# Layer 0 gathers each edge's row once, in edge order, through a table in device memory; the products and the placing matmuls are dealt out among their neighbours

## The chip, the cores and the metric

The kernel runs on one core of one Trainium2 chip. The metric is the device time of one execution in microseconds (us). The kernel before takes 4049.6 us, the median of three runs (4048.25 to 4054.19).

## The reference

A graph with 6,250 nodes of 64 features and 206,250 edges, sorted by `dst`; 6,250 of the edges are self loops. Each edge also has 32 features. Two layers run over the same edges:

```python
h = relu(layernorm(x))
# layer 0: a message per edge, averaged over the edges of a destination
z = concat(h[src], edge_attr)                  # 206250 x 96
m = relu(z @ W1 + b1) @ W2 + b2
h_new = segment_sum(m, dst) / max(deg, 1)
x = x + gamma * layernorm(h_new + h) + beta
# layer 1: four-head attention along the edges
h = relu(layernorm(x))
q, k, v = h[src] @ Wq, h[dst] @ Wk, h[dst] @ Wv     # 4 heads of 16
w = exp(clip(sum(q * k, per head), -10, 10))
x = x + segment_sum(w * v, src) / (segment_sum(w, src) + 1e-8)
```

## The kernel before

`prepare` computes h and the table A = h @ W1[:64] + b1 (one row of 64 float32 values, 256 bytes, per node), and writes it to device memory (`a_table`). So an edge's value before the relu is A[src] + edge_attr @ W1[64:], and W2 is applied after the sum over the edges.

`layer0` goes over 49 windows, one for each tile of 128 destination nodes. A window is a fixed stretch of 4,480 edges (35 columns of 128) that covers all edges of its tile; its start is a number computed on the chip (`window_starts`, a multiple of 32). A tile has 4,224 edges on average, so windows of neighbouring tiles overlap: 49 windows x 35 columns = 1,715 columns, where all edges are 1,612 columns. In a window:

- SyncE (SP) loads the edges' ids (L329, L330) and, with four transfers, the edges' features in four shifted copies (L334).
- GpSimd (POOL) gathers the rows A[src] with 35 indirect transfers of 128 rows each (L349), into one of two buffers. It takes them up as soon as the buffer of two windows ago is free. A wait for each of four chunks of a window lets TensorE start before all rows are there.
- VectorE (DVE) decodes the ids (L486 to L495), writes one-hot rows of the source tile of each edge (`bin_onehots`, L501, 5 instructions), the one-hot rows of the destination (`scatter`, L506, 35 instructions), and then the products `bin_places` (L511, 10 instructions in a row), which hold each edge's place in its bin's columns. After TensorE has counted, DVE takes the rank of each edge (L517 to L521) and writes one-hot rows of the rank (L523, 35 instructions).
- TensorE (PE) counts (L411), ranks (L419 to L422), and then places: 35 matmuls of `bin_places` by the rank's one-hot rows (L429). Their result is what layer 1 takes as its list of edges; ScalarE (ACT) copies it (L376) and writes it to device memory. Then nine groups of up to four columns follow: PE sums the edge part and the gathered part (L439, L443), ACT takes the relu (L387) and a small column beside it (L388), DVE splits the result in three bf16 parts (L530, L532), and PE adds the group to the sums of the tile with the `scatter` rows (L453). PE issues group g+1's sums ahead of group g's add. At the end DVE keeps the tile's row (L536).

The order on every engine is the order of the code; engines wait for each other by semaphores. In the part of PE's program that the change touches, placing stands ahead of the groups:

```python
for k in range(WT):                                   # L429
    last = pe.matmul(ppl[:, :], OHv[:, k, ...], RK[:, k, :], start=(k == 0), stop=(k == WT - 1))
last.then_inc(s_pl, 1)
```

The stages behind layer 0 (a short check that all edges were covered, `nodes`, `layer1`, `finish`) are not touched.

Of the kernel before, what the change touches and what calls it, by code (L numbers as in the profile page):

```python
# [11 lines left out]
ds = bass.ds  # L12
# [26 lines left out]
GCH = ((0, 2), (2, 4), (4, 6), (6, 9))  # L39
MW = F + 2  # L40
assert sum(RC) == WT and NT % 2 == 1

W = F + HEADS
# [20 lines left out]
def gnn(nc, x, src, dst, sampled, edge, w1, b1, w2, b2, gamma, beta, wq, wk, wv, out, stop=99):  # L65
    atable = nc.dram_tensor("a_table", [TABLE, F], F32).ap()
    parts_table = nc.dram_tensor("qkv_table", [NG * P, 9 * F], BF16).ap()
    id_rows = nc.dram_tensor("id_rows", [UNITS, 2 * UB * P], BF16).ap()
    with ExitStack() as keep:
# [30 lines left out]
        layer0(nc, t, src, dst, edge, atable, id_rows)  # L100
# [25 lines left out]
def prepare(nc, t, x, sampled, w1, b1, w2, b2, gamma, beta, wq, wk, wv, atable):  # L126
    with ExitStack() as ctx:
# [7 lines left out]
        st0 = sb("starts_f32", [1, NT])  # L135
        hT = sb("hT", [F + 1, 2, QT * P])
# [24 lines left out]
        def _(pool):  # L161
# [5 lines left out]
            pool.memset(t["eps"][:, :], LN_EPS).then_inc(s_iota, 1)  # L167

# [29 lines left out]
        def _(v):  # L198
# [11 lines left out]
            v.wait_ge(s_iota, 5)  # L210
# [17 lines left out]
            link(v.tensor_scalar(t["starts"][:, :], st0[:, :], float(STRIDE), None, ALU.mult))  # L228
# [44 lines left out]
def layer0(nc, t, src, dst, edge, atable, id_rows):  # L273
    with ExitStack() as ctx:
# [5 lines left out]
        G = [sb(f"gathered{n}", [P, WT * F]) for n in range(2)]  # L280
# [29 lines left out]
        s_g = [[sem(f"rows_in{n}_{c}") for c in range(len(GCH))] for n in range(2)]  # L310
# [8 lines left out]

        @block.sync  # L320
        def _(sp):
            for n in range(NT):
                s = n % 2
                start = sp.value_load(t["starts"][0:1, n:n + 1], min_val=0, max_val=N_EDGES)
                if n >= 2:
                    sp.wait_ge(s_dec, n - 1)
                    for c in range(len(GCH)):
                        sp.wait_ge(s_g[s][c], 16 * (n // 2) * (min(GCH[c][1] * QT, WT) - GCH[c][0] * QT))
# [4 lines left out]
                for q in range(QT):  # L333
                    sp.dma_start(eT[s][FE * q:FE * q + FE, :], edge[:, ds(start + q, WIN)]).then_inc(s_et[s], 16)  # L334
            for n in range(2):
                sp.wait_ge(s_id[n], 32 * ((NT + 1 - n) // 2))
                sp.wait_ge(s_et[n], 64 * ((NT + 1 - n) // 2))

        @block.gpsimd
        def _(pool):  # L340
            def gather(n, s, half):
                pool.wait_ge(s_id[s], half * 32 + 32)
                apart(pool, t)
                if not (isinstance(n, int) and n < 2):
                    pool.wait_ge(s_pre, n * NGR - NGR)
                    apart(pool, t)
                for c, (a, b) in enumerate(GCH):
                    for k in range(a * QT, min(b * QT, WT)):
                        pool.indirect_dma_start(G[s][:, k * F:k * F + F], None, atable,  # L349
                                                bass.IndirectOffsetOnAxis(ids[s][:, 0, k:k + 1], 0)).then_inc(s_g[s][c], 16)  # L350

            gather(0, 0, 0)
            gather(1, 1, 0)
            gather(2, 0, 1)
            with pool.Fori(0, (NT - 3) // 2) as o:
                gather(o * 2 + 3, 1, o + 1)
                gather(o * 2 + 4, 0, o + 2)
            for s in range(2):
                for c, (a, b) in enumerate(GCH):
                    pool.wait_ge(s_g[s][c], 16 * ((NT + 1 - s) // 2) * (min(b * QT, WT) - a * QT))  # L360

        @block.scalar
        def _(act):
# [26 lines left out]
            def window(n, s):  # L390
                counts(n)
                placed(n)
                for g in range(NGR):
                    relu(n, s, g)

# [8 lines left out]
        def _(pe):  # L404
            def bring(n, s):
# [19 lines left out]
                pe.wait_ge(s_rdy, n + 1)  # L425
                if not first:
                    pe.wait_ge(s_row, n)
                for k in range(WT):
# [784 lines left out]
```

## Time and profile before

| | |
|---|---|
| median of three runs | 4049.6 us |
| profiled execution | 4047.9 us |
| its span | 4046.1 us |
| layer 0 in it | 71.5 to 2448.7 us, 49 windows |
| PE busy | 61% of the span |
| DVE busy | 67% |
| ACT busy | 20% |
| POOL busy | 64% |
| TensorE's mean granted clock | 0.77 of full speed |

```profile
PE   4455555555555555555555554577877787777875
DVE  5556656666666566666666654678777787777876
POOL 2777777777777777777777771045555555555554
PEclk9666677666666676676666666589999898999998
```

Layer 0 is the even stretch of the first 24 slices; layer 1 begins at the 27th.

### The profile page before, as it was taken

The page shows a single profiled execution, that of the slowest core. Times are in us where ns is not written, and L with a number is a line of the kernel's source. Part 1 is how long each engine was busy: PE and PEld are TensorE (multiplying, and loading weights), DVE is VectorE, ACT ScalarE, POOL GpSimd, SP SyncE. Part 2 cuts the span into 40 slices and gives each one's busy share as a digit, 9 for nine tenths or more (in the row PEclk, how much of TensorE's full clock was granted, in tenths as well). Part 3 has the DMA queues.
Part 4 walks back from the last instruction along what each step waited for, and adds up shares of the span by engine and source line. Part 5 has one row for each costly group of instructions (what it writes and reads, how often), then busy time and mean ns, then how long its engine had stood idle before and what let it go on. Part 6 is the DMA issues. An engine that isn't in the chain of part 4 may idle for free. (4 is left out here: it accounts for less than half of the span.)

```text
span 4046.1 us, 81434 instructions
## 1 busy us (share of the span) xinstructions
PE 2452.7 (61%) x28686; PEld 2020.7 (50%) x28686; DVE 2699.3 (67%) x7882; ACT 818.1 (20%) x2133; POOL 2578.1 (64%) x2415
## 2 busy tenths in 40 slices
PE   4455555555555555555555554577877787777875
PEld 3344433333333433333333344367777777776775
DVE  5556656666666566666666654678777787777876
ACT  1001101000000011010000001333433343333432
POOL 2777777777777777777777771045555555555554
PEclk9666677666666676676666666589999898999998
DMA  4333333333333333333333320143333333333333
GB/s 88 71 72 70 70 70 74 81 77 73 70 70 71 71 71 71 71 75 80 77 71 70 70 47 5 45 152 125 112 115 113 116 124 113 114 114 121 116 114 91
DMA packets 156519, 345.81 MB, mean 85 GB/s; under 512 B 70604, under 2 KB 78572, under 8 KB 149996
## 3 DMA queue, kind: packets, MB, share of 16 engines
q1 hardware_dynamic: 94888, 283.87, 26.1%
q0 software_dynamic: 55008, 56.63, 7.0%
q8 instruction: 225, 3.69, 0.4%
q10 hardware_dynamic: 6372, 1.41, 0.2%
q14 instruction: 26, 0.21, 0.0%
HBM read 329.85 MB, written 11.91 MB: 84 GB/s over the span
## 5 line engine op out<-in xcount | busy, mean ns | idle before, releaser
L349 POOL DMA_INDIRECT gathered<-a_table,ids x1715 | 1846.2, 1076 | 592.2 <-issue 522.3
L992 POOL TENSOR_TENSOR messages<-messages 128x476 f32<-128x476 f32 x343 | 336.7, 982 | 754.5 <-DVE messages L1037 754.5
L530 DVE TENSOR_TENSOR messages<-messages 128x256 f32<-128x256 f32 (+1 forms) x441 | 184.4, 418 | 759.2 <-ACT messages L388 758.3
L916 PE MATMUL kv_up<-qkv_parts,gathers 128*128 128x128 bf16 x7203 | 480.9, 225 | 0.0
L995 POOL TENSOR_TENSOR messages<-messages 128x476 f32<-128x476 f32 x343 | 390.8, 1139 | 62.9 <-POOL messages L992 62.9
L916 PEld LDWEIGHTS kv_up<-qkv_parts,gathers 128*128 128x128 bf16 x7203 | 429.5, 101 | 0.3
L953 ACT COPY scatter<-scatter_turned 128x896 bf16<-128x896 bf16 x343 | 310.9, 906 | 552.4 <-PE scatter_turned L903 552.4
L429 PE MATMUL places<-rank_onehots,bin_places 128*98 128x128 bf16 x1715 | 189.0, 308 | 349.8 <-DVE rank_onehots L523 349.8
L1012 DVE TENSOR_SCALAR gathers<-id_rows_spread,iota_part_from 128x1792 bf16<-128x1792 bf16 x343 | 383.7, 1119 | 23.4 <-DMA id_rows_spread<-id_rows 23.4
L443 PE MATMUL before_relu<-gathered,identity_f 128*128 128x256 f32 (+1 forms) x882 | 305.6, 433 | 153.2 <-DMA gathered<-a_table,ids 153.2
L1037 DVE TENSOR_TENSOR messages<-kv_up,messages 128x448 f32<-128x448 f32 x343 | 214.3, 625 | 255.6 <-ACT messages L965 255.6
L925 PE MATMUL sums<-messages,scatter 128*128 128x204 bf16 x2401 | 283.4, 257 | 147.6 <-POOL messages L995 147.6
L429 PEld LDWEIGHTS places<-rank_onehots,bin_places 128*98 128x98 bf16 x1715 | 179.8, 199 | 356.3 <-DVE rank_onehots L523 356.3
L439 PE MATMUL before_relu<-w1b_diagonal,edges_turned 128*128 128x256 f32 (+1 forms) x882 | 348.8, 481 | 0.0
L903 PE MATMUL scatter_turned<-identity_bf,gathers 128*128 128x128 bf16 x2401 | 204.1, 226 | 188.2 <-issue 152.3
L453 PE MATMUL sums<-messages,scatter 128*128 128x198 bf16 x1715 | 253.1, 272 | 93.5 <-DVE messages L532 82.6
L387 ACT ACTIVATE messages<-before_relu 128x256 f32<-128x256 f32 (+1 forms) x441 | 167.5, 380 | 688.5 <-PE before_relu L443 686.9
L925 PEld LDWEIGHTS sums<-messages,scatter 128*128 128x128 bf16 x2401 | 200.9, 98 | 200.5 <-POOL messages L995 199.1
L506 DVE TENSOR_SCALAR scatter<-iota_rowb,place_of_dst 128x128 bf16<-128x128 bf16 x1715 | 290.0, 286 | 0.0
L419 PE MATMUL ranks<-bin_onehots,earlier_edges 128*128 128x441 bf16 x196 | 105.5, 538 | 302.7 <-DVE lowest L517 273.7
L523 DVE TENSOR_SCALAR rank_onehots<-iota_rowb,rank 128x128 bf16<-128x128 bf16 x1715 | 288.4, 286 | 0.0
L443 PEld LDWEIGHTS before_relu<-gathered,identity_f 128*128 128x128 f32 x882 | 193.6, 226 | 185.7 <-DMA gathered<-a_table,ids 168.0
(175 smaller groups left out, 3736.0 us busy)
## 6 DMA issues: line engine op xcount, KB each, us to landing
id_rows_spread<-id_rows SPq DMA_DIRECT2D x343, 448.0 KB, 3.6
edges_turned<-edge SPq DMA_DIRECT2D x196, 560.0 KB
gathered<-a_table,ids POOLq DMA_INDIRECT x1715, 2.4
qkv_table<-qkv_parts SPq DMA_DIRECT2D x1, 7200.0 KB, 25.6
a_table<-a_rows SPq DMA_DIRECT2D x13, 128.0 KB, 1.9
id_rows<-places_kept ACTq DMA_DIRECT2D x98, 12.2 KB
out<-x_nodes SPq DMA_DIRECT2D x1, 1536.0 KB
ids<-src SPq DMA_DIRECT2D x49, 17.5 KB
```

The lines of the kernel that those rows point to most:

```text
L349: pool.indirect_dma_start(G[s][:, k * F:k * F + F], None, atable, bass.IndirectOffsetOnAxis(ids[s][:, 0, k:k + 1], 0)).then_inc(s_g[s][c], 16)
L429: last = pe.matmul(ppl[:, :], OHv[:, k, :, :].rearrange("p c n -> p (c n)"), RK[:, k, :], start=(k == 0), stop=(k == WT - 1))
L439: pe.matmul(to, eT[s][:, :].rearrange("p (e k) -> p e k", k=WT)[:, :, g * QT], wd[:, 0:m, :], start=True, stop=False, skip_group_check=True)
L443: pe.matmul(to, t["idf"][:, :], G[s][:, g * QT * F:(g * QT + m) * F], start=False, stop=True, skip_group_check=True).then_inc(s_pre, 1)
L506: last = v.tensor_scalar(S[:, k, :], t["rowb"][:, :], dl[:, k:k + 1], None, ALU.is_equal)
L523: last = v.tensor_scalar(RK[:, k, :], t["rowb"][:, :], rank[:, k:k + 1], None, ALU.is_equal)
L916: last = pe.matmul(pkv[slot % 2][:, m * 2 * F:(m + 1) * 2 * F], GT[slot % 2][:, m, 1, :], t["qkv"][:, J * UB + m, part, F:3 * F], start=(p ...
L925: last = pe.matmul(acc[:, :], S[slot % KEEP][:, m * P:m * P + P], upper(msg[slot % 2], W)[:, m, :, :].rearrange("p c f -> p (c f)"), start ...
L953: act.copy(S[slot % KEEP][:, :], pst[:, :]).then_inc(s_s, 1)
L992: pool.tensor_tensor(m[:, :, 1, :], m[:, :, 0, :], top[:, :, 0, :], ALU.subtract).then_inc(s_r1, 1)
L995: pool.tensor_tensor(m[:, :, 2, :], m[:, :, 1, :], top[:, :, 1, :], ALU.subtract).then_inc(s_r2, 1)
L1012: v.tensor_scalar(GT[slot % 2][:, :, :, :].rearrange("p m c n -> p (m c n)"), idb[slot % 2][:, :], t["part1"][:, 0:1], None, ALU.is_equal) ...
```

## The change

1. The gathers no longer follow the windows. The 1,612 columns of all edges are cut in 48 blocks (44 of 35 columns, then 4 of 18). POOL gathers block by block into one of two buffers (`GB`), SP writes each block to a new table in device memory (`a_rows_by_edge`, one row per edge), and each window loads its 4,480 rows from there with one transfer into one of two new buffers (`rows_of_a`). A window waits until both the blocks up to its own `LAST_BLOCK` are written; the numbers are fixed at build time, and a window's start is cut back (with a minimum) where it would reach beyond them. `LAST_BLOCK` is 0, 2, 2 for windows 0, 1, 2, then n for windows 3 to 21, n-1 for windows 22 to 37, n-2 for windows 38 to 46, and 46 and 47 for the last two. SP's program is written out in the order of the blocks.
2. The 10 products on DVE are spread among the 35 `scatter` instructions.
3. PE's 35 placing matmuls are dealt out, four behind each group's sums, and ACT's copy and write of their result stand behind the window's last relu.
4. PE waits for the rows once per window, where it waited for four chunks.

```diff
+BLOCKS = [WT] * 44 + [18] * 4
+ENDS = [P * sum(BLOCKS[:m + 1]) for m in range(len(BLOCKS))]
+def last_block(n):
+    mean = N_EDGES * P / N_NODES
+    spare = 4.0 * (mean * n * max(NT - n, 0) / NT) ** 0.5
+    return next(m for m, e in enumerate(ENDS) if e >= min(mean * n + WIN + spare, ENDS[-1]))
...
+            def block_out(m):
+                first, k = ENDS[m] - P * BLOCKS[m], BLOCKS[m]
+                sp.wait_ge(s_gb[m % 2], 16 * sum(BLOCKS[m % 2:m + 1:2]))
+                sp.dma_start(a_rows[first:ENDS[m], :].rearrange("(p k) f -> p (k f)", k=k), GB[m % 2][:, 0:k * F]).then_inc(s_gw[m % 2], 16)
...
+            def rows_in(n, start):
+                for o in range(2):
+                    sp.wait_ge(s_gw[o], 16 * ((LAST_BLOCK[n] + 2 - o) // 2))
+                sp.dma_start(G[n % 2][:, :], a_rows[ds(start, WIN), :].rearrange("(p k) f -> p (k f)", k=WT)).then_inc(s_g[n % 2], 16)
+
+            for m in range(2):
+                block_ids_in(m)
+            for m in range(NB):
+                starts = {n: sp.value_load(...) for n in range(NT) if LAST_BLOCK[n] == m}
+                for n in starts:
+                    if n == min(starts):
+                        window_in(n, starts[n])
+                block_out(m)
+                if m + 2 < NB:
+                    block_ids_in(m + 2)
+                for n in starts:
+                    if n > min(starts):
+                        window_in(n, starts[n])
+                    rows_in(n, starts[n])
...
+            def gather(s, half, tiles):
+                pool.wait_ge(s_bi[s], half * 16 + 16)
+                if not (isinstance(half, int) and half == 0):
+                    pool.wait_ge(s_gw[s], half * 16)
+                for k in range(tiles):
+                    pool.indirect_dma_start(GB[s][:, k * F:k * F + F], None, atable,
+                                            bass.IndirectOffsetOnAxis(block_ids[s][:, k:k + 1], 0)).then_inc(s_gb[s], 16)
...
             def window(n, s):
                 counts(n)
-                placed(n)
                 for g in range(NGR):
                     relu(n, s, g)
+                placed(n)
...
+                if g == 0:
+                    pe.wait_ge(s_g[s], half * 16 + 16)
...
                 for g in range(NGR):
                     sums(n, s, half, g)
                     if g:
+                        placing(n, g - 1)
                         add(n, g - 1)
+                placing(n, NGR - 1)
                 add(n, NGR - 1)
...
+                for a, m in PIECES:
+                    for k in range(a, a + m):
+                        last = v.tensor_scalar(S[:, k, :], t["rowb"][:, :], dl[:, k:k + 1], None, ALU.is_equal)
+                        if k == WT - 1:
+                            last.then_inc(s_s, 1)
+                        if k == a:
+                            v.wait_ge(s_oh, n + 1)
+                        if k in (a, a + 3):
+                            c, places = ((0, slo), (1, dlo))[k > a]
+                            v.tensor_tensor(OHv[:, a:a + m, c, :], OH[:, a:a + m, :], wide(places[:, a:a + m], m, NT), ALU.mult)
```

`window_in` is SP's former code for a window's ids and features, with its two waits (the ids of two windows ago read, that window's sums done) and without the wait for gathers.

PE, from a window's last ranks to its first adds, before. `places` is the placing, `before_relu` a group's sums, `sums` its add:

```order
L422 MATMUL ranks<-earlier_tiles,identity_bf 128x49 x8
L429 MATMUL places<-rank_onehots,bin_places 98x128 x35
L439 MATMUL before_relu<-w1b_diagonal,edges_turned 128x256
L443 MATMUL before_relu<-gathered,identity_f 128x256
L439 MATMUL before_relu<-w1b_diagonal,edges_turned 128x256
L443 MATMUL before_relu<-gathered,identity_f 128x256
L453 MATMUL sums<-messages,scatter 128x198 x4
```

The same place after the change:

```order
L479 MATMUL ranks<-earlier_tiles,identity_bf 128x49 x8
L501 MATMUL before_relu<-w1b_diagonal,edges_turned 128x256
L504 MATMUL before_relu<-rows_of_a,identity_f 128x256
L501 MATMUL before_relu<-w1b_diagonal,edges_turned 128x256
L504 MATMUL before_relu<-rows_of_a,identity_f 128x256
L489 MATMUL places<-rank_onehots,bin_places 98x128 x4
L514 MATMUL sums<-messages,scatter 128x198 x4
```

The sums of the first two groups now stand ahead of all placing, and so ahead of the wait for the rank's one-hot rows.

DVE, the products in a window, before:

```order
L501 TENSOR_TENSOR bin_onehots<-bin_of,iota_rowb 128x343 x5
L506 TENSOR_SCALAR scatter<-iota_rowb,place_of_dst 128x128 x35
L511 TENSOR_TENSOR bin_places<-bin_onehots,src_from 128x7x49 x5
L511 TENSOR_TENSOR bin_places<-bin_onehots,dst_from 128x7x49 x5
L517 TENSOR_REDUCE lowest<-ranks 128x9 x3
```

The same place after, the first of five like pieces:

```order
L564 TENSOR_TENSOR bin_onehots<-bin_of,iota_rowb 128x343 x5
L570 TENSOR_SCALAR scatter<-iota_rowb,place_of_dst 128x128
L577 TENSOR_TENSOR bin_places<-bin_onehots,src_from 128x7x49
L570 TENSOR_SCALAR scatter<-iota_rowb,place_of_dst 128x128 x3
L577 TENSOR_TENSOR bin_places<-bin_onehots,dst_from 128x7x49
L570 TENSOR_SCALAR scatter<-iota_rowb,place_of_dst 128x128 x4
```

No two products are neighbours any more; the number of instructions is the same.

SP after the change, from the last two transfers of a window's features (window 3, L369) to the load of its rows, with the semaphores that SP waits for; in this order, for one block with one window:

```order
L369 DMA edges_turned<-edge 32x4480
L369 ISA
L369 DMA edges_turned<-edge 32x4480
L358 DMA a_rows_by_edge<-gathered 128x2240 [waits block_gathered1]
L353 DMA block_ids<-src 128x35
L374 ISA [waits block_out1,block_out0]
L374 DMA rows_of_a<-a_rows_by_edge 128x2240
```

The three last transfers are new, and so are the waits ahead of two of them.

## Rows read from the trace of the kernel before

**Rows 1.** Stretches ahead of, in and behind layer 0: start:end, length, busy by engine, clock.

```profile
0.00:71.50 71.50, 32.68 (x158) 30.61 (x158) 30.83 (x37) 13.99 (x28) 1.04 (x10) 1.00 0.24 54
71.50:2448.70 2377.20, 1258.93 (x9016) 915.03 (x9016) 1474.45 (x5881) 227.02 (x980) 1846.18 (x1715) 0.69 0.35 72
2448.70:4046.10 1597.40, 1161.08 (x19512) 1075.05 (x19512) 1194.07 (x1966) 577.11 (x1125) 730.90 (x690) 0.87 0.32 107
```

**Rows 2.** The gathers by their line: duration min/median/max in ns; time to landing.

```profile
L349 POOL DMA_INDIRECT gathered<-a_table,ids x1715: 940/945/5195, 71.5 to 2439.1; - x191
...
DMA to landing us min/median/max: 2.2/2.4/10.8
```

**Rows 3.** Waits from 500 to 2400 us: total, times, longest.

```profile
PE before_relu L443 <- DMA gathered<-a_table,ids: 117.1, 40, 5.4
```

**Rows 4.** Timeline, POOL and DVE: start, duration; last, the products (ns min/median/max).

```profile
1001.54 2.28 DVE L501 TENSOR_TENSOR bin_onehots<-bin_of,iota_rowb 128x343 bf16<-128x343 bf16 x5
1002.00 0.94 POOL L349 DMA_INDIRECT gathered<-a_table,ids  x1 [0.30 <-issue]
...
1009.52 5.19 POOL L349 DMA_INDIRECT gathered<-a_table,ids  x1 [0.30 <-issue]
1009.56 2.21 DVE L511 TENSOR_TENSOR bin_places<-bin_onehots,src_from 128x343 bf16<-128x343 bf16 x5
1011.69 2.20 DVE L511 TENSOR_TENSOR bin_places<-bin_onehots,dst_from 128x343 bf16<-128x343 bf16 x5
...
1056.01 4.73 POOL L349 DMA_INDIRECT gathered<-a_table,ids  x1 [0.30 <-issue]
...
1107.05 4.25 POOL L349 DMA_INDIRECT gathered<-a_table,ids  x1 [0.30 <-issue]
...
L511 DVE TENSOR_TENSOR bin_places<-bin_onehots,src_from x245: 501/504/514, 81.2 to 2411.1; 128x343 bf16<-128x343 bf16 x123
```

**Rows 5.** Timeline of one window, PE and DVE.

```profile
999.94 0.20 DVE L486 TENSOR_SCALAR tile_of<-ids 128x70 int32<-128x70 int32 x1 [0.15 <-issue]
...
1018.29 5.77 DVE L523 TENSOR_SCALAR rank_onehots<-iota_rowb,rank 128x128 bf16<-128x128 bf16 x35
...
1024.12 3.97 PE L429 MATMUL places<-rank_onehots,bin_places 128*98 128x128 bf16 x35 [7.02 <-DVE rank_onehots L523]
...
1031.04 0.54 PE L453 MATMUL sums<-messages,scatter 128*128 128x198 bf16 x4 [0.79 <-DVE messages L532]
...
1037.16 0.54 PE L453 MATMUL sums<-messages,scatter 128*128 128x198 bf16 x4 [0.15 <-DVE messages L532]
...
1040.34 0.70 PE L443 MATMUL before_relu<-gathered,identity_f 128*128 128x256 f32 x2 [2.05 <-DMA gathered<-a_table,ids]
...
1046.08 0.19 DVE L486 TENSOR_SCALAR tile_of<-ids 128x70 int32<-128x70 int32 x1
```

**Rows 6.** The granted clock in three stretches (columns as rows 1).

```profile
1024.10:1028.60 4.50, 4.48 (x37) 4.41 (x38) 0.00 (x0) 0.27 (x1) 3.58 (x4) 0.50 0.14 29
1028.70:1046.10 17.40, 12.98 (x70) 9.61 (x69) 7.79 (x20) 4.17 (x18) 13.20 (x14) 1.00 0.22 45
...
1086.80:1093.40 6.60, 4.21 (x15) 3.21 (x16) 0.89 (x3) 0.94 (x4) 5.08 (x6) 0.50 0.17 32
```

**Rows 7.** Timeline, two adds at the lower clock.

```profile
1090.20 0.87 PE L453 MATMUL sums<-messages,scatter 128*128 128x198 bf16 x4
...
1092.62 0.87 PE L453 MATMUL sums<-messages,scatter 128*128 128x198 bf16 x4
```

**Rows 8.** The page: SP's queue, and a small transfer to landing.

```profile
q1 hardware_dynamic: 94888, 283.87, 26.1%
...
a_table<-a_rows SPq DMA_DIRECT2D x13, 128.0 KB, 1.9
```

**Rows 9.** Timeline: DVE ahead of x's arrival; the last row kept of layer 0.

```profile
11.95 3.42 DVE L258 TENSOR_REDUCE st<-x_nodes 128x49 f32<-128x3136 f32 x1 [8.97 <-DMA x_nodes<-x_in]
...
2448.37 0.36 DVE L536 TENSOR_REDUCE attention_sums<-sums 128x198 f32 x1 [0.65 <-PE sums L453]
```

More of the change, by code:

```diff
@@ L38 @@
 FAR = 8192.0
-GCH = ((0, 2), (2, 4), (4, 6), (6, 9))
+BLOCKS = [WT] * 44 + [18] * 4
+ENDS = [P * sum(BLOCKS[:m + 1]) for m in range(len(BLOCKS))]
 MW = F + 2
-assert sum(RC) == WT and NT % 2 == 1
+assert sum(RC) == WT and NT % 2 == 1 and sum(BLOCKS) == ET
+def last_block(n):
+    mean = N_EDGES * P / N_NODES
+    spare = 4.0 * (mean * n * max(NT - n, 0) / NT) ** 0.5
+    return next(m for m, e in enumerate(ENDS) if e >= min(mean * n + WIN + spare, ENDS[-1]))
+LAST_BLOCK = [last_block(n) for n in range(NT)]
+BOUND_RUNS = []
+for n in range(NT):
+    if BOUND_RUNS and len(BOUND_RUNS[-1]) > 1 and ENDS[LAST_BLOCK[n]] - ENDS[LAST_BLOCK[n - 1]] == BOUND_RUNS[-1][2]:
+        BOUND_RUNS[-1][1] += 1
+    elif BOUND_RUNS and BOUND_RUNS[-1][1] == 1:
+        BOUND_RUNS[-1][1:] = [2, ENDS[LAST_BLOCK[n]] - ENDS[LAST_BLOCK[n - 1]]]
+    else:
+        BOUND_RUNS.append([n, 1, 0])
 W = F + HEADS
@@ L135, in prepare @@
         st0 = sb("starts_f32", [1, NT])
+        most = sb("latest_starts", [1, NT])
         hT = sb("hT", [F + 1, 2, QT * P])
@@ L270, in tiles, with layer0 @@
     return min(QT, WT - g * QT)
[L273 removed]
+def layer0(nc, t, src, dst, edge, atable, a_rows, id_rows):
     with ExitStack() as ctx:
@@ L362, in _ @@
+            whole = BLOCKS.count(WT)
+            gather(0, 0, WT)
+            gather(1, 0, WT)
+            with pool.Fori(0, whole // 2 - 1) as o:
+                gather(0, o + 1, WT)
+                gather(1, o + 1, WT)
+            for m in range(whole, NB):
+                gather(m % 2, m // 2, BLOCKS[m])
+            for n in range(2):
+                pool.wait_ge(s_gb[n], 16 * sum(BLOCKS[n::2]))
         @block.scalar
@@ L424, in bring, with placing @@
                     last.then_inc(s_rk, 1)
[L425 to L428, printed above, removed]
-                    last = pe.matmul(ppl[:, :], OHv[:, k, :, :].rearrange("p c n -> p (c n)"), RK[:, k, :], start=(k == 0), stop=(k == WT - 1))
-                last.then_inc(s_pl, 1)
+            def placing(n, g):
+                if g == 0:
+                    pe.wait_ge(s_rdy, n + 1)
+                    if not (isinstance(n, int) and n == 0):
+                        pe.wait_ge(s_row, n)
+                for k in range(g * QT, g * QT + tiles(g)):
+                    last = pe.matmul(ppl[:, :], OHv[:, k, :, :].rearrange("p c n -> p (c n)"), RK[:, k, :], start=(k == 0), stop=(k == WT - 1),
+                                     skip_group_check=True)
+                if g == NGR - 1:
+                    last.then_inc(s_pl, 1)
             def sums(n, s, half, g):
```

59 lines of the change are left out of this document (23 added, 36 removed).

## The prediction

> **What bounds the kernel now.** I read the stretches first, then the gathers by their line, the waits, and the timeline of a few windows. Layer 0 takes 2377 us of the span of 4046 [rows 1]; only it and a few instructions ahead of it change, so the 71.5 us before and the 1597 us behind stay. In layer 0 POOL issues 1715 gathers without a pause: the first starts at 71.5, the last at 2439.1 [rows 2], which is 2368.6 us with the last one's own 0.94, or 1.381 us for each. A plain one takes 0.945 us, and 0.30 us of issue lies between two [rows 2, 4]; nothing else stands on that engine. PE is what waits for it: 117 us in the 40 windows between 500 and 2400 us, 2.9 us in each [rows 3]. A window so takes 2368.6 / 49 = 48.3 us. The rest of the machine would be only a little quicker: without the wait for rows it would take 48.3 - 2.9 = 45.4 us. The end of layer 0 (2448.4, [rows 9]) is set by POOL with the window's own chain close behind, and both must fall.
>
> The gathers' mean is above their pitch of 1.245 because one of them per window is long: 5.19, 4.73 and 4.25 us in three windows in a row [rows 4], 4.72 on average, 3.8 more than the plain one. In the trace it stands while DVE writes the ten products (1009.56 to 1013.89), and ends about 0.8 us after them, whether it began before or within the burst. The same engine's earlier burst, the bin one-hot rows, lets a gather through in 0.94 us. Without the long ones a gather costs 1.381 - 3.8/35 = 1.272 us.
>
> **Part 1, gathers.** 1715 become 1612, 103 fewer: at 1.381 us that is 142 us of POOL. A block of 35 costs 35 x 1.272 = 44.5 us, plus the stalls in it.
>
> **Part 2, products.** DVE's ten products keep their 4.4 us in a window. What a gather seems to need is a moment early in it: it ends 0.82 us after the burst, so the moment is about 0.945 - 0.82 = 0.13 us after its start. Single products of 0.44 us meet this moment with a chance of 0.44 / 1.27 = 0.35, and then cost it 0.22 us: 10 x 0.35 x 0.22 = 0.8 us in a window in place of 3.8. The bounds are 0 (never met) and 3.8 (the DVE keeps POOL out between products too). I take 0.9, the nearer to the gathers that pass the `bin_onehots` burst unhindered. A block so takes p = 45.4 us (44.5 to 48.4).
>
> By the Trainium skill ("SBUF — State Buffer", "SBUF: two separate sides") GpSimd and VectorE share a pair of ports under an exclusive lock that whichever came first holds for its whole instruction. By this rule the long gather is that lock; it speaks against the spreading, since gathers that came first would now hold up products in ten places (second rival).
>
> **Part 3, placing.** In the window of rows 5, DVE decodes at 999.94 and has the rank's one-hot rows at 1024.1: 24.1 us that stay. Then PE places (3.97 us) and issues two groups' sums, and the first add comes at 1031.04: 6.9 us after the rows. Afterwards the two sums are done during DVE's rank rows, so that only the two splits of a group (0.9 us) and four placing matmuls (0.45 at the lower clock) stand there, beside each other: about 1.0 us to the first add, 5.9 us gained. Given back: placing in each group. A group takes (1037.16 - 1031.04)/4 = 1.53 us at clock 1.00 [rows 5, 6], of which PE works about 1.4, and placing's 35 matmuls, 3.97 us at clock 0.50, would be 2.0 at 1.00 if they follow the clock, 0.22 to 0.45 per group: 1.6 us at the high clock, 2.42 + 0.43 = 2.85 at the low one [rows 7]. Sum from the rank rows on: 1.0 + 0.5 (first add) + one group low 2.85 + six at 1.6 = 9.6 + last placing, split and add 1.2 + kept row 0.7 = 15.8. So 24.1 + 15.8 = 39.9 us for a window as clean as this one. It took 46.1 with a wait of 2.05, that is 44.1, where the mean is 45.4: the 1.3 us more are lower clock in others. DVE now changes its kind of instruction 20 times in a window, which the trace doesn't show: nothing, or at most 0.17 us for each (the pace of one such instruction, 5.77/35), 3.4 us. I take 0.8, nearer to nothing, since its bursts follow each other now without a gap. So w = 39.9 + 1.3 + 0.8 = 42 us (40 to 44). The copy of the places moves behind ACT's relus; ACT is idle there.
>
> **Part 4, the way through device memory.** Each block is written and each window's rows are read: twice 35 x 32 KB = 1.15 MB in 41 to 45 us. SP's queue moved 283.87 MB in 26.1% of the span, 1056 us: 4.3 us for 1.15 MB; with the 1.9 us that a small write takes to land [rows 8], 6.2 each. From a block's last issue to its rows on chip: 2.4 + 6.2 + 6.2, about 15 us. DMA is busy 0.35 of layer 0 [rows 1]; 8.6 us per window more make about 0.6. SP has three more issues per window and waits in order. Where POOL sets the pace, `window_in` of the next window waits for sums that ended some 12 us before the next block is full, so block_out is not late; where the windows set it, POOL is up to two blocks ahead and has slack. Also hidden: six iotas on POOL in `prepare`, before DVE's wait of 8.97 us for x [rows 9].
>
> **The sum.** Rows of window n are there at 71.5 + (blocks up to LAST_BLOCK) x p + 15; from there the groups take about 17.5 (all nine, the first ones at the low clock), and each window behind w. With p = 45.4 and w = 42 the layer ends at the latest of:
> - window 1 (three blocks): 71.5 + 136.2 + 32.5 + 47 x 42 = 2214
> - window 37 (37 blocks): 71.5 + 1679.8 + 32.5 + 11 x 42 = 2246
> - window 48 (1612/35 = 46.06 blocks): 71.5 + 2091 + 32.5 = 2195
>
> So 2246 against 2448.7: 203 us less, 4047.9 - 203 = 3845 in the profiled execution; the runs' median lies 1.7 above it, 3847. The start costs some 90 us (window 1 waits for block 2), and POOL's head start is used again because windows 22 and 38 need no new block: after each, windows follow each other by w, not by p. The forecast's own range takes p = 44.5, w = 40 (window 37: 2190, 3790) to p = 45.9, w = 44 (window 1: 2310, 3909).
>
> **Rivals.**
> 1. The spread products stall POOL as before, 3.8 us per window; that part of the change then doesn't do what it says. p = 48.4: window 37 ends it at 71.5 + 1791 + 32.5 + 462 = 2357, 3956. For it: gathers that begin within the burst wait for its end, not for the end of one product. Against: then products were back to back.
> 2. A product that comes while a gather runs waits for the gather. With 0.945 of 1.27 us covered and 0.47 us to wait on average, 10 x 0.74 x 0.47 = 3.5 us more on DVE's chain: w = 45.5, window 1 decides: 71.5 + 136 + 32.5 + 2139 = 2379, 3978. This is what the lock of the Trainium skill's page would do. Against: no product of any window took over 0.514 us [rows 4], though nearly every burst began while a gather ran.
> 3. The clock, on the other side. The clock rises after the placing burst, 4.5 us of PE without a gap at 0.50 [rows 6]. If the groups with their small gaps no longer lift it, all go at 2.85: 1.5 + 7 x 2.85 + 1.6 + 0.7 + 24.1 = 47.8 and window 1 decides: 71.5 + 136 + 36 + 47 x 47.8 = 2490, 41 us later than before: 4089. It turns slower from w = 47.0 on. Against: from 1086.8 to 1093.4 the clock was at 0.50 and rose again over groups alone, with no placing near [rows 6, 7].
> 4. The added transfers slow the gathers. At p = 50.9 ((50.9 - 0.9)/35 = 1.43 us per gather, 12% more than 1.272) the gain is gone: 4048. Against: the median of 1715 gathers, 0.945, is 5 ns from the shortest [rows 2], with DMA busy 0.35 beside them.
>
> **How the numbers follow.** A measurement of this kernel can tell some 0.2% (8 us) from no change. Chances: forecast 0.57; rival 1 0.17; rival 2 0.11; rival 3 0.09; rival 4 and what else lands within 8 us 0.04; other delays on SP's ordered queue beyond that 0.02. Faster 0.85, same 0.04, slower 0.11. The predicted time is 3847. The range 3785 to 3990 holds the forecast's cases with rivals 1 and most of 2.
>
> **What would show it.** The gathers x1612 with a maximum near 1.4 us, not 5, and a pitch near 1.27 (part 1, 2); in the waits, PE `before_relu` waiting for `rows_of_a` in windows 15 to 21 and 35 to 37 and hardly in 3 to 14 and 22 to 34; windows of 45 and 42 us by stretches; products of 0.44 us; the first add about 1 us after the rank rows, the clock at 1.00 for most of the groups. Wrong would be a maximum above 4 us (rival 1), longer products (rival 2), 0.50 through the groups (rival 3), POOL waiting for `block_out` (SP's queue).

## The result and the profile after

The changed kernel takes 3804.8 us (median of three runs, 3803.69 to 3808.52) in place of 4049.6: a ratio of 0.9395, 95% interval 0.9374 to 0.9416. The profiled execution took 3808.5 us, its span is 3806.7. All of the gain is in layer 0, which now ends at 2209.3 us; what lies behind it takes 1597.4 us in both kernels [rows 1, 9].

Stretches of the changed kernel, with the columns of rows 1 (length, busy time of PE, weight load, DVE, ACT and POOL, clock, DMA share, GB/s), and the row that ends layer 0:

```profile
71.50:2209.30 2137.80, 1204.36 (x9016) 898.65 (x9016) 1469.80 (x5883) 227.23 (x980) 1589.97 (x1611) 0.69 0.52 130
...
2208.89 0.36 DVE L602 TENSOR_REDUCE attention_sums<-sums 128x198 f32 x1 [0.65 <-PE sums L514]
```

PE, DVE and ACT do the same work in 239 us less. POOL's busy time fell from 1846 to 1590 us. The DMA share rose from 0.35 to 0.52.

The gathers and the products by their lines (count: ns min/median/max, first and last start in us):

```profile
L405 POOL DMA_INDIRECT gathered<-a_table,block_ids x1612: 941/947/1352, 70.2 to 2151.5; - x180
...
L577 DVE TENSOR_TENSOR bin_places<-bin_onehots,src_from x245: 500/508/520, 75.9 to 2180.7; 128x343 bf16<-128x343 bf16 x123
```

103 gathers fewer, the longest 1.35 us where it was 5.2 [rows 2], and one every (2152.5 - 70.2)/1612 = 1.292 us where it was 1.381 (2152.5 is the end of the last one). A product takes what it took [rows 4].

The starts of the windows, by the first DVE instruction of each, in five stretches of the changed kernel (x is one more than the number of windows between the two times):

```profile
L549 DVE TENSOR_SCALAR tile_of<-ids x10: 187/198/351, 232.5 to 593.3; 128x70 int32<-128x70 int32 x10
...
L549 DVE TENSOR_SCALAR tile_of<-ids x12: 188/199/354, 593.3 to 1088.6; 128x70 int32<-128x70 int32 x12
...
L549 DVE TENSOR_SCALAR tile_of<-ids x9: 188/190/200, 1088.6 to 1406.8; 128x70 int32<-128x70 int32 x9
...
L549 DVE TENSOR_SCALAR tile_of<-ids x9: 188/198/351, 1406.8 to 1768.7; 128x70 int32<-128x70 int32 x9
...
L549 DVE TENSOR_SCALAR tile_of<-ids x11: 186/199/351, 1768.7 to 2168.8; 128x70 int32<-128x70 int32 x11
```

That is 40.1 us per window for windows 2 to 10, 45.0 for 11 to 21, 39.8 for 22 to 29, 45.2 for 30 to 37 and 40.0 for 38 to 47. At 40 us the window's own chain sets the pace, at 45 us POOL does, with its block of 35 x 1.292 = 45.2. The changes lie where a window needs no new block (22, 38) and where the windows have used up what that gave them. In the 45 us stretches PE waits for rows, in the others hardly (waits of the changed kernel from 598 to 1093 us and from 1100 to 1395 us: total, times, longest):

```profile
PE before_relu L504 <- DMA rows_of_a<-a_rows_by_edge: 109.1, 11, 11.0
```

```profile
PE before_relu L504 <- DMA rows_of_a<-a_rows_by_edge: 4.2, 1, 4.2
```

The last window that POOL holds is 37. The timeline there, from the last gather of its block to the start of window 38:

```profile
1740.12 0.94 POOL L405 DMA_INDIRECT gathered<-a_table,block_ids  x1 [0.31 <-issue]
...
1742.58 0.37 SPq L358 DMA_DIRECT2D a_rows_by_edge<-gathered  x1
...
1747.02 0.34 SPq L374 DMA_DIRECT2D rows_of_a<-a_rows_by_edge  x1
...
1752.56 1.22 PE L504 MATMUL before_relu<-rows_of_a,identity_f 128*128 128x256 f32 x2 [10.47 <-DMA rows_of_a<-a_rows_by_edge]
...
1768.74 0.35 DVE L549 TENSOR_SCALAR tile_of<-ids 128x70 int32<-128x70 int32 x1
```

From the gather's end to its rows in use 11.5 us, and 16.2 more to the window's end; then eleven windows of 40.0 us: 1741.1 + 27.7 + 440.5 = 2209.3.

### The profile page after: what moved, and what is told of

The parts are those of the page before. It is cut to its first block and busy times, and to the rows that moved or that the text cites. A ratio compares the mean times of both kernels' runs of the same rounds, so it can differ in the third digit from the quotient of the medians.

```text
span 3806.7 us, 81399 instructions
## 1 busy us (share of the span) xinstructions
PE 2398.5 (63%) x28686; PEld 2005.2 (53%) x28686; DVE 2694.9 (71%) x7882; ACT 818.3 (21%) x2133; POOL 2325.4 (61%) x2318
## 5 line engine op out<-in xcount | busy, mean ns | idle before, releaser
L405 POOL DMA_INDIRECT gathered<-a_table,block_ids x1612 | 1591.1, 987 | 559.3 <-issue 491.2
L504 PE MATMUL before_relu<-rows_of_a,identity_f 128*128 128x256 f32 (+1 forms) x882 | 321.3, 452 | 273.1 <-DMA rows_of_a<-a_rows_by_edge 273.1
L501 PE MATMUL before_relu<-w1b_diagonal,edges_turned 128*128 128x256 f32 (+1 forms) x882 | 383.1, 523 | 0.0
L504 PEld LDWEIGHTS before_relu<-rows_of_a,identity_f 128*128 128x128 f32 x882 | 208.0, 241 | 317.7 <-DMA rows_of_a<-a_rows_by_edge 290.0
L570 DVE TENSOR_SCALAR scatter<-iota_rowb,place_of_dst 128x128 bf16<-128x128 bf16 x1715 | 341.4, 263 | 0.0
L975 PE MATMUL q_up<-qkv_parts,gathers 128*128 (+1 forms) x7203 | 279.4, 197 | 0.0
L969 PEld LDWEIGHTS scatter_turned<-identity_bf,gathers 128*128 128x128 bf16 x2401 | 165.0, 100 | 200.2 <-issue 162.9
```

The source lines that it names most:

```text
L405: pool.indirect_dma_start(GB[s][:, k * F:k * F + F], None, atable, bass.IndirectOffsetOnAxis(block_ids[s][:, k:k + 1], 0)).then_inc(s_gb[s ...
L501: pe.matmul(to, eT[s][:, :].rearrange("p (e k) -> p e k", k=WT)[:, :, g * QT], wd[:, 0:m, :], start=True, stop=False, skip_group_check=True)
L504: pe.matmul(to, t["idf"][:, :], G[s][:, g * QT * F:(g * QT + m) * F], start=False, stop=True, skip_group_check=True).then_inc(s_pre, 1)
L570: last = v.tensor_scalar(S[:, k, :], t["rowb"][:, :], dl[:, k:k + 1], None, ALU.is_equal)
L969: last = pe.transpose(pst[:, m * P:m * P + P], GT[slot % 2][:, m, 0, :], t["idb"][:, :])
```

## The experiments

Twelve kernels. The first question is what each part is worth, alone and with the others; "ahead" is the placing ahead of the groups, "burst" the ten products in a row. The kernel before, run again beside them, took 4047.7 to 4050.9 us (medians), so two or three us between two rows are no difference.

| table | products | placing | measured (us) | ratio to before, 95% | layer 0 ends |
|---|---|---|---|---|---|
| no | burst | ahead | 4049.6 | before | 2448.7 |
| no | burst | dealt | 4047.8 | 0.9992 (0.9982 to 1.0002) | 2447.8 |
| no | spread | ahead | 3893.0 | 0.9610 (0.9594 to 0.9626) | 2290.9 |
| no | spread | dealt | 3890.3 | 0.9615 (0.9599 to 0.9631) | 2287.7 |
| yes | burst | ahead | 3965.9 | 0.9794 (0.9777 to 0.9810) | 2371.4 |
| yes | burst | dealt | 3948.9 | 0.9753 (0.9737 to 0.9770) | 2354.6 |
| yes | spread | ahead | 3902.5 | 0.9641 (0.9625 to 0.9657) | 2305.7 |
| yes | spread | dealt | 3804.8 | 0.9395 (0.9374 to 0.9416) | 2209.3 |

### Placing back ahead of the groups

```diff
                 bring(n, s)
+                for g in range(NGR):
+                    placing(n, g)
                 for g in range(NGR):
                     sums(n, s, half, g)
                     if g:
-                        placing(n, g - 1)
                         add(n, g - 1)
-                placing(n, NGR - 1)
```

and `placed(n)` ahead of the relus on ACT.

> The changed kernel with placing back ahead of the groups (and ACT's copy of the places back ahead of its relus). Theory A (POOL's pace and the window's own chain together set the end, the placing is on that chain): a window that doesn't wait for rows takes 45.2 us in place of 40.0, so window 1 decides: 70 + 136 + 24 + 47 x 45.2 = 2354 us for the end of layer 0 in place of 2209, total 3950. Theory B (POOL alone sets the pace, 45.2 us per block, and the placing was hidden): 3805 to 3820, within 15 us of the changed kernel.

Measured: 3902.5 us, 98 more than the changed kernel. Theory B falls. Theory A had the mechanism and a window too long: there is no wait for rows left, and the windows' starts are (2262.1 - 233.0)/46 = 44.1 us apart, where I had 45.2.

```profile
L549 DVE TENSOR_SCALAR tile_of<-ids x47: 186/188/199, 233.0 to 2262.1; 128x70 int32<-128x70 int32 x47
```

So the placing ahead costs 4.1 us on a window's chain (44.1 against 40.0). If the chain of the kernel before is as long (its products stand in a burst), it is 44.1 us, and not the 45.4 of window less wait: the wait for gathered rows, 2.9 us long [rows 3], cost 48.3 - 44.1 = 4.2 us. The kernel with the table alone, below, has the burst too, and holds both kinds of window. Its windows 15 to 21 and 38 to 47 from start to start (columns as rows 1), and PE's wait for rows in the first stretch; in the second there is none:

```profile
822.30:1159.60 337.30, 186.82 (x1288) 130.96 (x1288) 211.08 (x841) 32.47 (x140) 262.83 (x245) 0.66 0.49 125
1884.90:2327.40 442.50, 246.23 (x1840) 179.16 (x1840) 301.29 (x1202) 46.41 (x200) 324.24 (x296) 0.69 0.49 124
...
PE before_relu L504 <- DMA rows_of_a<-a_rows_by_edge: 19.8, 7, 4.3
```

That is 48.2 us per window with a wait of 2.8, and 44.2 without: 3.9 us for 2.8, at a mean granted clock of 0.66 against 0.69. Behind such a wait of the kernel before the granted clock was 0.50 (TensorE's 1.2 GHz) [rows 6, third row], and a group took 2.4 us there in place of 1.5 [rows 5, 7]. It isn't always so: in the 45 us windows of the changed kernel a wait of 9.9 us (109.1/11) costs 5, since part of it lies over PE's wait for the rank's rows (25.4 us in 7 windows of the 40 us stretch).

Here the windows set the pace and hold SP's queue: SP now waits 768 us in front of the edges' load (L369) for sums between 250 and 2150 us, and POOL's gathers wait twice for their block's ids, 26.3 us in all. That costs nothing: POOL is ahead, and PE waits for no rows between 250 and 2290 us.

### Products back in a burst

```diff
-                for a, m in PIECES:
-                    for k in range(a, a + m):
-                        ...
+                for k in range(WT):
+                    last = v.tensor_scalar(S[:, k, :], t["rowb"][:, :], dl[:, k:k + 1], None, ALU.is_equal)
+                last.then_inc(s_s, 1)
+                v.wait_ge(s_oh, n + 1)
+                for c, places in enumerate((slo, dlo)):
+                    for a, m in PIECES:
+                        v.tensor_tensor(OHv[:, a:a + m, c, :], OH[:, a:a + m, :], wide(places[:, a:a + m], m, NT), ALU.mult)
```

> The changed kernel with the ten products back in one burst behind the scatter rows. Theory A (a burst keeps POOL out until its end, single products don't): one gather of 4.2 to 5.2 us per window again, POOL's block 48.5 us in place of 45.2, the last gather ends at about 2305, layer 0 at 2349, total 3945. Theory B (the long gathers came from reading ids and rows by windows, and went with the table): gathers stay below 1.4 us, total 3805.

Measured: 3948.9 us, as theory A had it to 4 us. The long gathers are back with the table in place, so they came from the burst. One of them in the timeline, with the burst around it:

```profile
1026.59 4.26 POOL L405 DMA_INDIRECT gathered<-a_table,block_ids  x1 [0.30 <-issue]
```

```profile
1025.69 2.21 DVE L574 TENSOR_TENSOR bin_places<-bin_onehots,src_from 128x343 bf16<-128x343 bf16 x5
1027.82 2.20 DVE L574 TENSOR_TENSOR bin_places<-bin_onehots,dst_from 128x343 bf16<-128x343 bf16 x5
```

It ends at 1030.85, 0.83 us after the burst (1030.02), though it began 0.9 us into it.

### The table alone

Both undone, the table kept.

> The changed kernel with both products and placing as before: only the table, 1612 gathers in edge order. Theory A: POOL 48.5 us per block and windows of 45.2: window 37 decides, 70 + 37 x 48.5 + 24 + 11 x 45.2 = 2385, total 3981, some 70 us less than the kernel before. Theory B (the table's 103 gathers are the gain): 4048 - 103 x 1.38 = 3906 or less. Theory C (the table costs as much as it brings, by its start and its transfers): 4048.

Measured: 3965.9 us, 84 less than before. Theory A was 15 us too high, with its window of 45.2 (11 windows of 1.0 us less are 11 of them). Theory B's "or less" fails: it is more than 3906. POOL's saving is there, the last gather ends at 2299.2 in place of 2440.0, 141 us earlier; but the layer now ends 72 us behind it (2371.4), where it was 9, because window 37 waits for its block and eleven windows of 44.2 us follow.

### The other two without the table

In the kernel before: both, the products alone, the placing alone.

> The kernel before with the products spread and the placing dealt out, without the table: 1715 gathers by windows. Theory A: POOL sets the pace at 1.29 us per gather: 70 + 1715 x 1.29 + 8 = 2290, total 3890, so that the table is worth 85 us on top of the two. Theory B (the table is needed for the others to pay): above 4000.

> The kernel before with only the products spread. Theory A: POOL needs 1715 x 1.29 / 49 = 45.1 us per window, the window's own chain 45.4: the two are level, some waits of each stay, layer 0 ends 110 to 135 us earlier, total 3915 to 3940. Theory B (the chain hides it): 4040 to 4048.

> The kernel before with only the placing dealt out. Theory A (POOL sets the pace at 48.3 us per window, so a shorter chain only waits longer): 4040 to 4048, and PE's waits for gathered rows grow from 2.9 to 6 to 8 us per window. Theory B (the placing is the gain): 3850 to 3900.

Measured: 3890.3, 3893.0 and 4047.8 us. Both together came as theory A had it; the placing alone is no change, and PE's wait for gathered rows grew from 117 to 246 us in the 40 windows between 500 and 2400 us (waits of the kernel with the placing alone):

```profile
PE before_relu L448 <- DMA gathered<-a_table,ids: 245.6, 40, 7.3
```

The products alone were expected at 3915 to 3940 and gave 3893: the chain is 44.1 us, not 45.4, so POOL's 45.1 us per window stay the bound, and the placing adds 3 us to that, within the intervals.

The table's worth so depends on its company. With products spread and placing ahead it costs some 10 us (3902.5 against 3893.0, intervals that just touch): POOL's fewer gathers make the windows' chain the bound, 44.1 us per window in place of 45.1, but window 2 begins at 233.0 in place of 169.8, and 46 windows win back 46 of these 63 us. With the placing dealt too it brings 85.5 us. The placing brings 98 us with table and spread products, 17 with the table and the burst, and nothing clear of noise without the table (3 and 2).

### Blocks in step with the windows

The sum says that the end is set by window 37 and eleven windows of 40 us behind it, while POOL's last gather ends at 2152.5. A window moves on by 33 columns, a block by 35.

```diff
-BLOCKS = [WT] * 44 + [18] * 4
+BLOCKS = [22, 21] + [33] * 47 + [18]
```

with POOL's loop over blocks of 33, so that each window needs one new block.

> The changed kernel with other blocks: 22 and 21 columns, then 47 of 33, then 18 (a window moves on by 33 columns, so each window needs exactly one new block). Theory A (the end is the latest of what POOL's pace and the windows' chain give, now window 37 plus eleven windows of 40 us): every window now waits for its block at 33 x 1.292 = 42.6 us, no window runs behind; the end is the last gather's (2152) minus 23 for the last block, plus 26 to the end of window 47, plus 40 for window 48: 2195 in place of 2209, total 3791. Theory B (only the number of gathers counts, or two more transfers of blocks cost): 3805 or more.

Measured: 3793.5 us, ratio 0.9362 (0.9346 to 0.9377); expected 3791. The windows are (2156.0 - 281.6)/44 = 42.6 us apart from the fifth window on, all at POOL's pace, and layer 0 ends at 2195.6:

```profile
L548 DVE TENSOR_SCALAR tile_of<-ids x45: 186/198/351, 281.6 to 2156.0; 128x70 int32<-128x70 int32 x45
...
L601 DVE TENSOR_REDUCE attention_sums<-sums x5: 363/364/365, 2028.8 to 2195.2; 128x198 f32 x5
```

The gain over the changed kernel is 11 us; the two intervals overlap, so what carries it is the place of the end in the profile, which moved by 13.7 us, where 14 had been worked out.

### What in the burst keeps the gathers out

The one-hot burst (five instructions of the same size and with two inputs as well) held no gather for long: none above 1.30 us in the kernel before. It doesn't leave them alone, though, as one of [rows 4] may suggest. A gather that meets one of its instructions ends 0.82 us behind that instruction, and not behind the burst. Here is the longest of them (the instruction that it met, and the burst), and one that met a split of the messages, which has two inputs as well (kernel before):

```profile
2355.18 1.30 POOL L349 DMA_INDIRECT gathered<-a_table,ids  x1 [0.30 <-issue]
2355.15 0.51 DVE L501 TENSOR_TENSOR bin_onehots<-bin_of,iota_rowb 128x343 bf16<-128x343 bf16 x1
...
2354.29 2.22 DVE L501 TENSOR_TENSOR bin_onehots<-bin_of,iota_rowb 128x343 bf16<-128x343 bf16 x5
...
2394.31 1.18 POOL L349 DMA_INDIRECT gathered<-a_table,ids  x1 [0.31 <-issue]
...
2394.25 0.42 DVE L530 TENSOR_TENSOR messages<-messages 128x256 f32<-128x256 f32 x1 [3.10 <-ACT messages L388]
```

The first ends at 2356.48, its instruction at 2355.66, the burst only at 2356.51; the second ends at 2395.49, the split at 2394.67. So the question is why a gather is held through all ten products. Two of the differences were tried, each in a burst: the inputs' order, and the gaps in the output.

```diff
-    v.tensor_tensor(OHv[:, a:a + m, c, :], OH[:, a:a + m, :], wide(places[:, a:a + m], m, NT), ALU.mult)
+    v.tensor_tensor(OHv[:, a:a + m, c, :], wide(places[:, a:a + m], m, NT), OH[:, a:a + m, :], ALU.mult)
```

> The changed kernel with the products in one burst, and with the two inputs of each product swapped (the broadcast places first, the one-hot rows second, as in the one-hot burst that let gathers through). Theory A (what the first input is decides whether a burst keeps POOL out): gathers below 1.4 us, total 3800 to 3810. Theory B (the burst as such, whatever the order of its inputs): a gather of 4.2 to 5.2 us per window, as with the burst unswapped, total near 3945.

```diff
+    both = sb("places_from_1", [P, WT, 2], BF16)     # slo and dlo beside each other
+    for a, m in PIECES:
+        v.tensor_tensor(OHv[:, a:a + m, :, :], OH[:, a:a + m, :], both[:, a:a + m, :], ALU.mult)
```

> The changed kernel with the products back in one burst, but written as five instructions of 686 elements that write the source and the destination part together, without the gaps of 49 elements in the output (same values, same layout). Theory A (the strided output is what told this burst from the one-hot burst, which lets gathers through): longest gather below 1.4 us, total 3790 to 3805. Theory B (the multiplication of two tensors in a burst keeps POOL out, whatever the output's stride): gathers of 4 to 5 us, total 3940.

Measured: 3951.1 and 3934.0 us. Neither is the cause; the longest gathers are 5.2 and 4.9 us:

```profile
L405 POOL DMA_INDIRECT gathered<-a_table,block_ids x1612: 941/947/5196, 70.4 to 2307.8; - x180
```

```profile
L404 POOL DMA_INDIRECT gathered<-a_table,block_ids x1612: 940/944/4852, 70.3 to 2287.8; - x180
```

Left are, among others, the operation (a multiplication against a comparison) and the other input (a full tensor against one short row read again and again). That wasn't tried, and stays open.

### Products in pairs

```diff
-                        if k in (a, a + 3):
-                            c, places = ((0, slo), (1, dlo))[k > a]
-                            v.tensor_tensor(OHv[:, a:a + m, c, :], ...)
+                        for c, places in ((0, slo), (1, dlo)) if k == a else ():
+                            v.tensor_tensor(OHv[:, a:a + m, c, :], ...)
```

> The changed kernel with the ten products in five pairs (both of a piece behind its first scatter row), 0.93 us each. Theory A (a gather needs a moment of its start free of products, and is held to the end of what stands without a gap): a pair is met with a chance of 0.93/1.25 and costs 0.46 us on average, 5 x 0.34 = 1.7 us per window in place of the 0.64 us now measured, longest gather 1.9 us; POOL's last gather 45 to 50 us later, total 3845. Theory B (any two products without a gap keep POOL out through the scatter rows behind them, until the DVE pauses): gathers of 4 us and more, total near 3945. Theory C (only the sum of the products' time counts): 3805 as now.

Measured: 3904.6 us; no theory had it. The longest gather, 1.69 us, is near A's, the cost is not: 100 us in place of 40. The timeline of this kernel shows why:

```profile
1049.46 0.50 DVE L576 TENSOR_TENSOR bin_places<-bin_onehots,src_from 128x343 bf16<-128x343 bf16 x1
1049.76 1.45 POOL L405 DMA_INDIRECT gathered<-a_table,block_ids  x1 [0.30 <-issue]
1049.89 0.50 DVE L576 TENSOR_TENSOR bin_places<-bin_onehots,dst_from 128x343 bf16<-128x343 bf16 x1
...
1051.45 0.50 DVE L576 TENSOR_TENSOR bin_places<-bin_onehots,src_from 128x343 bf16<-128x343 bf16 x1
1051.51 1.69 POOL L405 DMA_INDIRECT gathered<-a_table,block_ids  x1 [0.30 <-issue]
1051.88 0.50 DVE L576 TENSOR_TENSOR bin_places<-bin_onehots,dst_from 128x343 bf16<-128x343 bf16 x1
```

The gathers fall in step with the pairs. One that is held ends 0.8 us after the pair (1051.21 after 1050.39), the next starts 0.3 us later, at 1051.51, just after the next pair has begun, and is held for its whole length: 0.75 us each time, and one gather per pair of 1.99 us. "A chance of meeting" was the wrong picture: one hold sets where the next gather meets the next product.

### The whole products, in step

> The blocks in step with the windows (22, 21, 47 of 33, 18), and the five whole products of 686 elements, each behind a piece's first scatter row. Theory A of burst_whole (no stall with such an output): the 31 us that the products now cost POOL go, total 3793 - 31 = 3762. Theory B (they hold a gather that starts within them): 5 x (0.8/1.25) x 0.4 = 1.3 us per window in place of 0.64, total 3825.

The edit is the five whole products of 0.86 us, one behind each piece's first scatter row, on top of the blocks in step. Measured: 3884.7 us, 91 more than the blocks in step alone; both theories fall, again by the lock step: the products start every 1.92 us, and the gathers behind them are held to 1.61 us each.

```profile
1051.64 0.87 DVE L573 TENSOR_TENSOR bin_places<-bin_onehots,places_from 128x686 bf16<-128x686 bf16 x1
1051.70 1.61 POOL L404 DMA_INDIRECT gathered<-a_table,block_ids  x1 [0.30 <-issue]
1053.56 0.86 DVE L573 TENSOR_TENSOR bin_places<-bin_onehots,places_from 128x686 bf16<-128x686 bf16 x1
1053.62 1.62 POOL L404 DMA_INDIRECT gathered<-a_table,block_ids  x1 [0.30 <-issue]
```

### One product behind every fifth one-hot row

If the spacing decides, products at the gathers' own pace (1.25 us) should cost next to nothing.

```diff
                 for k in range(WT):
                     last = v.tensor_scalar(S[:, k, :], ...)
+                    if k % 5 == 0:
+                        product(k // 5)                # 7 of the 10
...
                 for k in range(WT):
                     last = v.tensor_scalar(RK[:, k, :], ...)
+                    if k % 5 == 0 and 7 + k // 5 < 10:
+                        product(7 + k // 5)            # the other 3
```

on top of the blocks in step.

> The blocks in step, and the products spread evenly: one behind every fifth one-hot instruction, seven among the scatter rows and three among the rank rows, so that one starts every 0.43 + 5 x 0.163 = 1.24 us, the pace of a free gather (1.25). Theory A (the cost of a product is set by whether the gathers fall in step with them; a gather held once starts the next 0.3 us after its end, with its moment just behind the next product): at most one short hold per run of products, the gathers' excess beside products falls from 31 us to about 10, total 3793 - 21 = 3772. Theory B (a product costs its chance meeting, whatever the spacing): 31 us stay, total 3793. Theory C (the longer rank stretch with three products more lengthens DVE's way to the placing, but POOL sets the pace): no cost beyond 2 us, in the last window.

Measured: 3759.3 us over five rounds, ratio 0.9283 (0.9270 to 0.9296), the best of all and 45 us less than the changed kernel. POOL's busy time in the same 1612 gathers fell from 1589.2 (blocks in step) to 1556.7 us:

```profile
L405 POOL DMA_INDIRECT gathered<-a_table,block_ids x1612 | 1589.2, 986 | 559.6 <-issue 491.1 <-DMA block_ids<-src 68.5
```

```profile
L405 POOL DMA_INDIRECT gathered<-a_table,block_ids x1612 | 1556.7, 966 | 559.6 <-issue 490.9 <-DMA block_ids<-src 68.6
```

The time fell by 34. Counted gather by gather over the two traces, by what VectorE does 0.13 us after a gather's start: the products held 131 gathers for 29.7 us in all with the blocks in step, and hold 12 for 2.3 us now. In the timeline of this kernel each product falls in a gather's second half, and the gather keeps its 0.94 us, one after the other:

```profile
1002.24 0.94 POOL L405 DMA_INDIRECT gathered<-a_table,block_ids  x1 [0.30 <-issue]
1002.87 0.50 DVE L561 TENSOR_TENSOR bin_places<-bin_onehots,dst_from 128x343 bf16<-128x343 bf16 x1
1003.49 0.94 POOL L405 DMA_INDIRECT gathered<-a_table,block_ids  x1 [0.30 <-issue]
1004.12 0.50 DVE L561 TENSOR_TENSOR bin_places<-bin_onehots,src_from 128x343 bf16<-128x343 bf16 x1
```

Theory A's mechanism holds, with a size on the low side (34 where it had 21).

## Why the prediction was right

It forecast 3847 us, with 3785 to 3990; measured were 3804.8. The mechanism, the binding window (37) and the order of the terms hold; the gain of 245 us was put at 203. All three terms of its sum were too long, so no error hid another. Its steps, one by one:

- **Gathers.** A block was to take 45.4 us; it takes 45.2. Thirty-seven of them end at 1741.1, where the sum had 1751.3 (1.3 of the 10 us are an earlier start).
- **Products.** No gather above 1.35 us. A chance of meeting of 0.35 at 0.22 us each gave 0.8 us per window; in the trace 125 of the 490 products (0.26) hold a gather, for 0.23 us on average and 28.3 us in all, 0.58 per window. That the size is near is partly luck, for the picture of a chance was wrong: the pairs and the whole products show that gathers fall in step with products. It was also wrong that the one-hot burst lets gathers pass unhindered. The same count gives 8.6 us for the one-hot instructions and 23.4 us for the splits of the messages in the changed kernel; the forecast had these without naming them, in its 1.272 us per gather where the plain pitch is 1.245. In the changed kernel a product starts every 0.91 or 1.07 us, and a held gather's follower slips between them (1006.07, held to 1.35 us, and then 1007.72 with 0.94 in the timeline of the changed kernel).
- **Placing.** The first add was to come 1.0 us after the rank rows. In window 22, 1106.88 + 5.93 = 1112.81 is their end and 1113.58 the first add, 0.8 us. A group was to take 2.85 us at the lower clock and 1.6 at the higher; it takes 2.8 and 1.6:

```profile
1106.88 5.93 DVE L589 TENSOR_SCALAR rank_onehots<-iota_rowb,rank 128x128 bf16<-128x128 bf16 x35
```

```profile
1113.58 0.84 PE L514 MATMUL sums<-messages,scatter 128*128 128x198 bf16 x4
...
1116.39 0.87 PE L514 MATMUL sums<-messages,scatter 128*128 128x198 bf16 x4
...
1118.24 0.53 PE L514 MATMUL sums<-messages,scatter 128*128 128x198 bf16 x4
...
1119.84 0.53 PE L514 MATMUL sums<-messages,scatter 128*128 128x198 bf16 x4
```

- **The window, w = 42.** This term was mis-sized: it is 40.0. The sum itself had given 39.9; two additions were wrong. The 1.3 us for "lower clock in others" were the after-effect of the waits for rows, which is gone where nobody waits (44.1 us in the kernel with the placing ahead, 44.2 with the table alone). The 0.8 us for DVE changing its kind of instruction are nothing: in the window at 999.17 the rank rows are ready 24.2 us after its start, as before. Eleven windows make 21.5 us.
- **The way through device memory.** 15 us from a block's last issue to its rows in use: 11.5 from its end. The write took 4.3 us to land and the read 5.5 (medians), where 6.2 stood for each. The groups then 17.5: 16.2. SP's order cost nothing to be seen there: it issued the block's write 1.5 us after the last gather's end. 4.8 us together.

10.2 + 21.5 + 4.8 = 36.5, and the layer ended 36.5 us before the forecast 2245.8.

- **Rival 1** (spreading doesn't help) and **rival 2** (a product waits for a running gather): no gather above 1.35 us, no product above 0.520 us. By the lock of the Trainium skill ("SBUF — State Buffer", "SBUF: two separate sides"), held for a whole instruction by whoever came first, products would have waited; the trace disagrees on that side, since a product that starts within a gather takes its 0.50 us (1002.87 above, in the last experiment's kernel). It agrees that a gather waits for the product. **Rival 3** (the clock): it rises within the first groups, with the placing dealt out. From 1030.8 to 1044.0 it was 0.96 in the changed kernel:

```profile
1030.80:1044.00 13.20, 12.17 (x91) 10.74 (x90) 6.78 (x17) 3.50 (x15) 10.15 (x11) 0.96 0.65 126
```

- **Rival 4** (transfers slow the gathers): DMA share 0.52, median gather 0.947 against 0.945.

What would be seen was forecast as waits for rows in windows 15 to 21 and 35 to 37; they begin at 11 and 30, because the windows, at 40.0 and not 42, catch up sooner.

## What to carry to other kernels

Where two engines run level, write the end as the latest of several chains (blocks so far x the producer's pace, plus the windows left x the consumer's): it told which term binds, what each part is worth alone and together, and where a better cut of the blocks lies. A part may be worth nothing (placing alone), or even cost (the table with products spread alone), and 98 or 85 us once the others stand. And take a wait out of a period with care: one of 2.8 us on TensorE cost 3.9, with a lower clock behind it, and one of 9.9 us that lay partly over another wait cost 5.

## What the hardware showed

- A gather by indirect DMA on GpSimd (0.945 us, one every 1.25) was held in every kernel by products of two tensors on VectorE that stood some 0.13 us after its start: all 125 that met one in the changed kernel took 1.12 to 1.35 us and ended 0.82 us after the product, and the ones that met the burst took 4.1 to 5.2 us and ended 0.82 us after the burst. A product that began 0.145 us or more after a gather's start, or ended 0.13 us or less after it, held none (changed kernel, and the kernel with a product behind every fifth row). The products lose nothing (0.50 us each in every kernel).
- Two other kinds of VectorE instruction with two input tensors hold a gather too, but for one instruction at most: the gather took up to 1.30 us where it met one of the five comparisons in a row, and up to 1.31 us where it met a split of the messages (changed kernel). There a one-hot instruction itself took up to 0.57 us in place of 0.51. Why the burst of products is not left at an instruction's end, as the burst of comparisons is, stays open; neither the order of the inputs nor the gaps of the output explain it.
- The gathers fall in step: single products at a pitch of 1.0 us cost 0.6 us per window, pairs every 1.99 us cost one full hold of 0.75 us each (100 us in all), and products at the gathers' own pitch of 1.24 us cost 2.3 us in the whole layer.
